# AdaLN, attention, LSTM and quantized FFN on one core: states and products of the FFN rounded by conversion to 8-bit integers

**Profile.** The page is one execution under the profiler, slowest core; times in us unless marked ns, Lnnn a source line. Parts: engine busy times, 40 slices in busy tenths (PEclk is TensorE's granted clock), DMA queues, the critical chain, the costliest instruction groups (busy, mean ns, idle before and its releaser), DMA issues.

```text
span 326.5 us, 8995 instructions
## 1 busy us (share of the span) xinstructions
PE 259.7 (80%) x3354; PEld 158.9 (49%) x3354; DVE 227.0 (70%) x1075; ACT 181.3 (56%) x566; POOL 70.4 (22%) x95
## 2 busy tenths in 40 slices
PE   2628957998989999998898989889888888757233
PEld 1427735656675556565555656554444444322100
DVE  5887885788876767776866875555565655567775
ACT  4338984765757767577526665643244242259480
POOL 3712155920001049400100000010000000006533
PEclk9955975999967999999879997997999999987855
DMA  4324301000001000000000000000000000000003
GB/s 92 103 55 111 68 0 32 3 2 2 5 3 32 2 3 2 3 4 1 2 2 3 3 2 2 1 2 2 0 3 3 0 3 2 0 0 3 0 0 128
DMA packets 7355, 5.59 MB, mean 17 GB/s; under 512 B 1680, under 2 KB 6032, under 8 KB 7312
## 3 DMA queue, kind: packets, MB, share of 16 engines
q1 hardware_dynamic: 7024, 4.89, 6.1%
q10 hardware_dynamic: 288, 0.13, 0.1%
HBM read 2.40 MB, written 1.05 MB: 11 GB/s over the span
## 4 chain that ended last, share of the span: by engine, by line
PE 45%; DVE 27%; ACT 18%; issue 6%; DMA 1%; SPq 0%; ACTq 0%; DVEq 0%; POOL 0%
PE bank L1332 16%; PE bank L1391 8%; ACT tanh_c L990 5%; ACT gates_sb L985 4%; DVE h_hi L1837 4%; DVE prod L1829 4%; DVE gates_sb L1832 4%; PE bank L1251 3%; PE bank L1054 3%; DVE neg_max L1616 3%; PE bank L1192 2%; PE bank L1242 2%; PE bank L1136 2%; DVE h_ffn L1904 1%; PE bank L1099 1%
## 5 line engine op out<-in xcount | busy, mean ns | idle before, releaser
L1391 PE MATMUL bank<-ident_b,zero_w 128*128 128x512 bf16 x272 | 78.6, 389 | 0.0
L985 ACT ACTIVATE gates_sb<-bank 128x64 f32<-128x64 f32 x128 | 28.7, 224 | 65.6 <-PE bank L1332 62.2
L1332 PEld LDWEIGHTS bank<-h_hi,wh_hi 128*128 128x128 f16 x508 | 23.8, 98 | 70.6 <-DVE h_hi L1837 63.7
L1829 DVE SCALAR_TENSOR_TENSOR prod<-gates_sb 128x32 f32<-128x32 f32 x128 | 24.6, 192 | 38.8 <-ACT gates_sb L985 34.9
L1332 PE MATMUL bank<-h_hi,wh_hi 128*128 128x16 f16 x508 | 33.0, 173 | 22.3 <-DVE h_hi L1837 21.5
L990 ACT ACTIVATE tanh_c<-gates_sb 128x16 f32<-128x16 f32 x128 | 27.7, 216 | 41.3 <-DVE gates_sb L1832 38.2
L1837 DVE TENSOR_TENSOR h_hi<-o_scaled,tanh_c 128x16 f16<-128x16 f32 x128 | 22.5, 176 | 25.7 <-ACT tanh_c L990 25.4
L1332 PE MATMUL bank<-h_lo,wh_hi 128*128 128x16 f16 x508 | 32.6, 172 | 0.0
L1391 PEld LDWEIGHTS bank<-ident_b,zero_w 128*128 128x128 bf16 x272 | 22.5, 99 | 20.6 <-issue 9.8
L1251 PE MATMUL bank<-x1T,wx_sb 128*128 128x128 f32 x128 | 31.3, 335 | 0.0
L1332 PE MATMUL bank<-h_hi,wh_lo 128*128 128x16 f16 x508 | 31.1, 170 | 0.0
(11 more groups left out here) (235 smaller groups left out, 461.1 us busy)
## 6 DMA issues: line engine op xcount, KB each, us to landing
xT_sb<-xT SPq DMA_DIRECT2D x4, 256.0 KB, 4.3
v_all<-v_tok SPq DMA_DIRECT2D x16, 64.0 KB, 2.1
outT<-probs SPq DMA_DIRECT2D x4, 256.0 KB, 2.8
v<-v_tok SPq DMA_DIRECT2D x16, 32.0 KB, 1.9
wh_sb<-Wh SPq DMA_DIRECT2D x1, 256.0 KB, 2.9
wx_sb<-Wx SPq DMA_DIRECT2D x1, 256.0 KB, 2.9
ffn_nat<-w_down SPq DMA_DIRECT2D x1, 176.0 KB, 3.3
ffn_nat<-w_gate SPq DMA_DIRECT2D x1, 128.0 KB, 2.6
```

The costliest lines, as they stand in the source:

```text
L985: A.activation(gates_sb[:, now, 0:GATES * B], bank[(t // BANK_STEPS) % 2][:, slot:slot + GATES * B], ACT.Tanh, scale=scale).then_inc(gates ...
L1332: ins = E.matmul(bank[dst][:, col:col + B], w[:, g * P:(g + 1) * P], h[:, part, :], start=False, stop=True, skip_group_check=True)
L1391: E.matmul(bank[1 - ((t + 1) // BANK_STEPS) % 2][:, :], zero_w[:, :], ident_b[:, :].unsqueeze(1).broadcast_to([P, 4, P]), start=False, sto ...
L1829: V.scalar_tensor_tensor(out=prod[:, :], in0=G[:, now, 0:2 * B], scalar=1.0, in1=G[:, now, 3 * B:5 * B], op0=ALU.add, op1=ALU.mult).then_i ...
```

**Old kernel.**

| what | us |
|---|---|
| median of 3 runs | 327.45 (327.13 to 332.43) |
| the profiled execution, its own time | 328.31 |
| its span, from the first to the last instruction | 326.5 |
| TensorE busy in the span | 259.7 (80%) |
| VectorE busy | 227.0 (70%) |
| ScalarE busy | 181.3 (56%) |
| POOL busy | 70.4 (22%) |

**Task.**

```
def _act_fake_quant(x, clip_factor):
    scale = sigmoid(clip_factor) * max(abs(x)) / 127
    return clip(round(x / scale), -128, 127) * scale
xq   = _act_fake_quant(hidden, clip_x)
gate = xq @ quant(w_gate).T        # 352 outputs
up   = xq @ quant(w_up).T
h    = _act_fake_quant(silu(gate) * up, clip_down)
out  = x1 + h @ quant(w_down).T
```

**Patch.** States and products are no longer rounded by adding and subtracting a large constant with a clip between. One instruction multiplies by the reciprocal of the scale and writes an 8-bit integer, which rounds and clips; a copy then writes bf16. The 8-bit tensors `xq_8` and `hq_8` lie in the memory of two tensors that are no longer used.

- States: VectorE converts and copies chunks 0, 2 and 3; ScalarE converts chunk 1. A wait on `xscales` stands behind the reciprocal on VectorE.
- Products: ScalarE converts two pieces of chunk 0, chunks 1 and 2 whole and one piece of chunk 3. VectorE converts the other three pieces and does all copies. POOL has no part in it.
- TensorE waits once for each chunk.
- The additions of `x1` stand between the copies on VectorE, and the output scale is computed before the first conversion.
- In the last chunk of the products, the largest of the first product is taken before VectorE's own product.
- Chunk 3's addition and store are made in two halves of 256 tokens.
- The dummy Silu that loads ScalarE's table writes to a tensor of its own.

```diff
@@ -12,6 +12,7 @@
 F16 = mybir.dt.float16
 BF16 = mybir.dt.bfloat16
 I32 = mybir.dt.int32
+I8 = mybir.dt.int8
...
+
+        xq_8 = sin_part[:, :, :, :].rearrange("p c h e -> p (c h e)")[:, 0:TOK // 4].bitcast(I8)
+        hq_8 = v_0[:, :, :, :].rearrange("p t g e -> p (t g e)")[:, 0:IC * TOK // 4].bitcast(I8).rearrange("p (k t) -> p k t", k=IC)
...
-        stored = [sem(f"stored{i}") for i in range(NQUAD)]
...
-        PIECES_H = [(0, slice(k, k + 1)) for k in range(IC)] + [(c, slice(0, IC)) for c in range(1, NQUAD - 1)] + [
-            (NQUAD - 1, slice(k, k + 1)) for k in range(IC)]
-        ON_DVE = IC
+
+        X_ON_ACT = (1,)
+        ALL_K = slice(0, IC)
+        H_ON_ACT = ((0, slice(0, 1)), (0, slice(1, 2)), (1, ALL_K), (2, ALL_K), (3, slice(0, 1)))
+        H_ON_DVE = ((0, slice(2, 3)), (3, slice(1, 2)), (3, slice(2, 3)))
+
+        H_ORDER = ((0, slice(2, 3)), (0, slice(0, 1)), (0, slice(1, 2)), (3, slice(1, 3)), (1, ALL_K), (2, ALL_K), (3, slice(0, 1)))
+        H_LAST = {0: 3, 1: 5, 2: 6, 3: 7}
+        STORES = [(c, slice(0, QUAD)) for c in range(NQUAD - 1)] + [(NQUAD - 1, slice(h * QUAD // 2, (h + 1) * QUAD // 2)) for h in range(2)]
...
-            for c in range(NQUAD):
-                sp.wait_ge(out_ready, c + 1)
-                sp.dma_start(outT[:, c * QUAD:(c + 1) * QUAD], out_sb[:, c, :]).then_inc(stored[c], 16)
-            for c in range(NQUAD):
-                sp.wait_ge(stored[c], 16)
+            for n, (c, part) in enumerate(STORES):
+                sp.wait_ge(out_ready, n + 1)
+                sp.dma_start(outT[:, c * QUAD + part.start:c * QUAD + part.stop], out_sb[:, c, part]).then_inc(stored[n], 16)
+            for n in range(len(STORES)):
+                sp.wait_ge(stored[n], 16)
...
-
-            for n, (c, ks) in enumerate(PIECES_H):
-                if n == ON_DVE:
-                    continue
-                gp.wait_ge(hclip, n + 1)
-                tok = slice(c * QUAD, (c + 1) * QUAD)
-                G.tensor_scalar(hq[:, ks, tok], h_ffn[:, ks, tok], 1.0, -MAGIC, ALU.mult, ALU.add).then_inc(hq_ready, 1)
...
-            A.activation(silu_g[:, 0, 0:2], clip_sb[:, :], ACT.Silu)
+            A.activation(silu_first[:, :], clip_sb[:, :], ACT.Silu)
             ac.wait_ge(xscales, 1)
-            for c in range(NQUAD):
+            for c in X_ON_ACT:
                 tok = slice(c * QUAD, (c + 1) * QUAD)
-                A.activation(hidden[:, tok], hidden[:, tok], ACT.Copy, scale=xscale[:, 1:2], bias=MAGIC).then_inc(xrounded, 1)
+                A.activation(xq_8[:, tok], hidden[:, tok], ACT.Copy, scale=xscale[:, 1:2]).then_inc(xrounded, 1)
...
-            for c, ks in PIECES_H:
+            for c, ks in H_ON_ACT:
                 tok = slice(c * QUAD, (c + 1) * QUAD)
-                A.activation(h_ffn[:, ks, tok], h_ffn[:, ks, tok], ACT.Copy, scale=xscale[:, 5:6],
-                             bias=MAGIC).then_inc(hrounded, 1)
+                A.activation(hq_8[:, ks, tok], h_ffn[:, ks, tok], ACT.Copy, scale=xscale[:, 5:6]).then_inc(hrounded, 1)
...
             for c in range(NQUAD):
+                pe.wait_ge(hq_ready, H_LAST[c])
                 for k in range(IC):
                     rows = P if k < IC - 1 else I_LAST
-                    piece = max(n for n, (cn, ks) in enumerate(PIECES_H) if cn == c and ks.start <= k)
-                    if piece == ON_DVE:
-                        pe.wait_ge(hq_dve, 1)
-                    else:
-                        pe.wait_ge(hq_ready, piece + 1 - (piece > ON_DVE))
                     ins = E.matmul(bank[2 + c][:, :], fqT[0:rows, 2, k, :], hq[0:rows, k, c * QUAD:(c + 1) * QUAD],
                                    start=(k == 0), stop=(k == IC - 1))
                 ins.then_inc(down_psum, 1)
...
                 V.reciprocal(xscale[:, k + 1:k + 2], xscale[:, k:k + 1]).then_inc(xscales, 1)
+                v.wait_ge(xscales, n + 1)
...
             for c in range(NQUAD):
                 tok = slice(c * QUAD, (c + 1) * QUAD)
-                v.wait_ge(xrounded, c + 1)
-                V.tensor_scalar(hidden[:, tok], hidden[:, tok], MAGIC + QMAX, MAGIC - QMAX - 1.0, ALU.min, ALU.max).then_inc(xclip, 1)
-                v.wait_ge(xclip, c + 1)
-                V.tensor_scalar(xq[:, tok], hidden[:, tok], -MAGIC, None, ALU.add).then_inc(xq_ready, 1)
+                if c in X_ON_ACT:
+                    v.wait_ge(xrounded, X_ON_ACT.index(c) + 1)
+                else:
+                    V.tensor_scalar(xq_8[:, tok], hidden[:, tok], xscale[:, 1:2], None, ALU.mult).then_inc(xrounded_v, 1)
+                    v.wait_ge(xrounded_v, c + 1 - sum(a < c for a in X_ON_ACT))
+                V.tensor_copy(xq[:, tok], xq_8[:, tok]).then_inc(xq_ready, 1)
...
                 k = ORDER[POOLED]
                 if c >= 1:
                     largest(c - 1, POOLED - 1)
+                if c == NQUAD - 1:
+                    largest(c, 0)
                 v.wait_ge(silu_done, (c + 1) * IC)
                 V.scalar_tensor_tensor(out=h_ffn[:, k, c * QUAD:(c + 1) * QUAD], in0=bank[3 + 2 * POOLED][:, :],
                                        scalar=gu_scale[:, 1, k:k + 1], in1=silu_g[:, c % 2, :],
                                        op0=ALU.mult, op1=ALU.mult).then_inc(h_done, 1)
-                for i in range(POOLED - 1):
-                    largest(c, i)
+                if c < NQUAD - 1:
+                    for i in range(POOLED - 1):
+                        largest(c, i)
                 largest(c, POOLED)
...
-            for n, (c, ks) in enumerate(PIECES_H):
+            then(V.tensor_scalar(xscale[:, 2:3], fscale[:, 2, 0:1], xscale[:, 4:5], None, ALU.mult))
+
+            def round_h(n):
+                c, ks = H_ON_DVE[n]
                 tok = slice(c * QUAD, (c + 1) * QUAD)
-                v.wait_ge(hrounded, n + 1)
-                V.tensor_scalar(h_ffn[:, ks, tok], h_ffn[:, ks, tok], MAGIC + QMAX, MAGIC - QMAX - 1.0, ALU.min, ALU.max).then_inc(hclip, 1)
-                if n == ON_DVE:
-                    v.wait_ge(hclip, n + 1)
-                    V.tensor_scalar(hq[:, ks, tok], h_ffn[:, ks, tok], -MAGIC, None, ALU.add).then_inc(hq_dve, 1)
-            then(V.tensor_scalar(xscale[:, 2:3], fscale[:, 2, 0:1], xscale[:, 4:5], None, ALU.mult))
-            for c in range(NQUAD):
+                V.tensor_scalar(hq_8[:, ks, tok], h_ffn[:, ks, tok], xscale[:, 5:6], None, ALU.mult).then_inc(hrounded_v, 1)
+
+            def whole_h(n, on_act, on_dve):
+                c, ks = H_ORDER[n]
+                tok = slice(c * QUAD, (c + 1) * QUAD)
+                if on_act:
+                    v.wait_ge(hrounded, on_act)
+                if on_dve:
+                    v.wait_ge(hrounded_v, on_dve)
+                V.tensor_copy(hq[:, ks, tok], hq_8[:, ks, tok]).then_inc(hq_ready, 1)
+
+            def add_x1(n):
+                c, part = STORES[n]
+                at = c * QUAD
                 v.wait_ge(down_psum, c + 1)
-                V.scalar_tensor_tensor(out=out_sb[:, c, :], in0=bank[2 + c][:, :], scalar=xscale[:, 2:3],
-                                       in1=x1T[:, :, :].rearrange("p s b -> p (s b)")[:, c * QUAD:(c + 1) * QUAD],
+                V.scalar_tensor_tensor(out=out_sb[:, c, part], in0=bank[2 + c][:, part], scalar=xscale[:, 2:3],
+                                       in1=x1T[:, :, :].rearrange("p s b -> p (s b)")[:, at + part.start:at + part.stop],
                                        op0=ALU.mult, op1=ALU.add).then_inc(out_ready, 1)
+
+            round_h(0)
+            whole_h(0, None, 1)
+            whole_h(1, 1, None)
+            whole_h(2, 2, None)
+            round_h(1)
+            round_h(2)
+            whole_h(3, None, 3)
+            whole_h(4, 3, None)
+            add_x1(0)
+            whole_h(5, 4, None)
+            add_x1(1)
+            whole_h(6, 5, None)
+            add_x1(2)
+            add_x1(3)
+            add_x1(4)
```

More of the change, by code:

```diff
@@ L160, in adaln_attention_lstm_ffn @@
         sig = sb("sig", [P, 2], F32)
+        silu_first = sb("silu_first", [P, 2], F32)
         amax = sb("amax", [P, 8], F32)
@@ L318, in adaln_attention_lstm_ffn @@
         xrounded = sem("xrounded")
-        xclip = sem("xclip")
+        xrounded_v = sem("xrounded_v")
         hrounded = sem("hrounded")
+        hrounded_v = sem("hrounded_v")
         xq_ready = sem("xq_ready")
@@ L328, in adaln_attention_lstm_ffn @@
         h_pool = sem("h_pool")
-        hclip = sem("hclip")
         hq_ready = sem("hq_ready")
-        hq_dve = sem("hq_dve")
         down_psum = sem("down_psum")
         out_ready = sem("out_ready")
-        stored = [sem(f"stored{i}") for i in range(NQUAD)]
+        stored = [sem(f"stored{i}") for i in range(NQUAD + 1)]
         GATE_SCALES = ((slice(0, GATE_ORDER_IFO * P), 0), (slice(GATE_ORDER_IFO * P, GATES * P), 1))
```

**After the run.** The edit saved 1.3% of the run time.

The changed kernel takes 322.93 us (median of 4 runs, 322.08 to 324.48), the kernel before 327.29 beside it (4 runs, 326.18 to 332.43). The run of 332.43 was in a slower state of the chip and is left out of the ratio. That ratio is 0.987, with a 95% interval from 0.9836 to 0.9904: faster by 1.3%, clear of no change, and within the 2% that the forecast called the same. The forecast was 324.0 us. The profiled execution took 322.7 us, its span is 320.9 us.

What follows compares the result with a forecast made beforehand. Bounds: the states' rounding row and ScalarE's pace behind it, VectorE's last reductions, then VectorE's clips and the queue of stores. -0.39-0.25-2.86=-3.5 off the median of 327.45 gives about 324.0 us, range 322.8 to 326.8.

Steps and rivals of the forecast that it cites:

- the 2% that the forecast called the same: Whole kernel: times between 320.9 and 334.0 us count as no change, given chance 0.96; faster 0.02, slower 0.02.
- Prices: VectorE's byte instructions: 0.49 us for a rounding; copies 0.42 for 512 columns, 0.69 for 1024, 1.22 for 1536.
- States: Rounding of the states ahead of the first gate matmul: first copy done at 292.64 instead of 293.03, -0.39 us.
- Last reductions: End of the gate and up products: one reduction moves ahead of the last product, two follow instead of three, -0.25 us.
- Products and output: Last stage, from output scale to last landing: VectorE's conversions, copies and additions, last issue 320.64, end 323.64, -2.86 us.
- The walk: Last stage, each engine's instructions timed in order: additions 0 and 1 delay no copy, TensorE late afterwards, last addition ends 320.60.
- The tail: After the last store's issue: 2.5 us to landing of 128 KB, then 0.5 to the end of the span.
- last issue to the end of the span about 3.0: Sign to look for in the changed profile: last store's issue to the span's end takes about 3.0 us.
- The sum: Whole kernel: -0.39-0.25-2.86=-3.5 us, span 323.0, forecast about 324.0 us.
- the text's main case: Whole kernel: the forecast itself, 323.4 to 324.6 us by the landing and the pointer operand's price, chance 0.62.
- Slow bytes: Rival on VectorE: byte instructions at one element a cycle, 0.75 us for 512 columns, giving 328.1 us; chance 0.12.
- The full clock at the end: Rival on TensorE in the last stage: clock rises, three matmuls take 0.8 us, end 0.9 earlier, 323.1 us; chance 0.08.

**Why the prediction was right, and by how much it was off.**

- **Prices.** 0.49 forecast for a rounding, 0.481 measured; 0.42 and 0.421 for a copy of 512; 0.69 and 0.694 for 1024; 1.22 and 1.218 for 1536. The rule of the Trainium skill (Vector Engine (DVE) Microarchitecture Reference, 5.1), with no condition on width for two elements at a time, held for bytes; its four at a time for two-byte operands on both sides held for 16-bit integers (0.289 us for 512).
- **States.** -0.39 forecast, -0.37 measured. ScalarE's pace passed it on through the gate and up products, as argued.
- **Last reductions.** -0.25 forecast, 3.35 to 3.10 measured, and shown by putting the reduction back.
- **Products and output.** The walk gave 320.60-310.37=10.23 us from the second reciprocal to the last addition's end, the trace 10.22. Its waits came where it put them: none ahead of the first two additions, TensorE late ahead of the last two. That the slowed clips go, as the text says, is the larger part of the gain by the sum from the traces (1.8 of 2.6 us). What the walk did not ask is whether another order does better; without additions between the copies it is 9.72.
- **The tail.** This is the term that was mis-sized: "I take 2.5, the quickest of the output's". The half landed 2.0 us after its issue. The bounds were a load of 128 KB (2.3) and the queued 256 KB (2.8), and the true value lay below both. The sign "last issue to the end of the span about 3.0" came as 2.6. The halving, counted at nothing, is worth 0.25 us, a little over the 0 to 0.2 that the text gave. The rule of the Trainium skill that was set against it (SBUF — State Buffer, "The DMA setup-cost knee") was read too far: it has about 2 us fixed for each transfer, but it also adds a part that grows with the bytes, an estimated 0.3 us from 128 to 256 KB by that section's formula. Here it was 0.5 (2.0 and 2.5). A straight line through these two gives an estimated 1.5 us as the fixed part, less than the 2 of the Trainium skill. What counts at the end is the landing of the last store alone, so the halves gain.
- **The sum.** -3.5 forecast from the first reciprocal on, 31.36-35.31=-3.95 measured; the tail alone makes up the difference. The medians differ by 4.36, 0.4 more, which is less than the part ahead moves from one execution to the next. The text expected no difference up to 289 us and its range has no term for one, though that part alone came out up to 3.4 us apart. That the median of 322.93 stayed above the range's low end of 322.8 was in part luck; it lies below the 323.4 to 324.6 of the text's main case.
- **The rivals.** Slow bytes did not occur; made artificially slow, they turned the sign as worked out, and cost another 1.3 us beside POOL's first products, which the text did not have. The full clock at the end did not come in the changed kernel and came late in one experiment by itself. Brought about from the states on it is worth 1.4 us. In the last stage it moved the last addition by 0.93, about the text's 0.9, but the end only by 0.65: the stores then came closer together, and the halves landed after 2.4 us.

**What to carry to other kernels.**

Walk an in-order engine's list with prices from the nearest rows, one start after the other: here it gave the 10.22 us of a stage to 0.01. Count each engine's passes before and after: VectorE's did not get fewer in the last stage, and what went were stalls and waits. For a last store take the landing of an unqueued transfer of its own size, and count on a later one when the stores ahead of it move closer (2.0 us became 2.3 to 2.5 here). Before an instruction is put ahead of another that a second engine waits for, ask how far that engine's start moves; and where a stage runs TensorE at its low clock, price that as a term of its own.

**What the runs showed of the hardware that was not expected.**

- A byte copy on VectorE that meets POOL's product took 2.59 us instead of 0.43: it ended 0.3 us after POOL's two products.
- From 16-bit integers to bf16 an instruction over 512 columns takes 0.29 us, even with a minimum and a maximum in it; the plain copy from bytes takes 0.42, though bytes are the smaller data.
- The granted clock can rise at the very end of a stage by itself (0.99 from 317 us in one profile), and 38 matmuls on zeros in the waits kept it at 1.00 from the last state to the last matmul.
- The part ahead of the change ended anywhere between 288.1 and 291.5 us in equal code, a spread of 3.4 us, nearly as much as the whole change is worth.
